# A fused adaLN block on one core: first and last slots ordered by pair, and filler products left out

**Trace summary.** One profiled execution on the slowest core, in us unless ns is written; L12 is line 12 of the kernel. 1 busy time (PEld: TensorE's weight loads), 2 busy tenths in 40 slices (PEclk: granted clock), 3 DMA queues, 4 the chain that ended last, 5 costly groups with the idle time before them and its releaser, 6 DMA issues.

```text
span 379.9 us, 7536 instructions
## 1 busy us (share of the span) xinstructions
PE 350.4 (92%) x2211; PEld 307.8 (81%) x2211; DVE 314.9 (83%) x1059; ACT 284.1 (75%) x592; POOL 284.0 (75%) x257
## 2 busy tenths in 40 slices
PE   2987899999999999999999999989999998988789
PEld 1636788889999998889999999979998987876666
DVE  4578667799999998889898999889997888888840
ACT  3346878888999898879898898969887885645430
POOL 6012646499988898879887988699887986887861
PEclk9989999999999999999999999999999999999999
DMA  7702011201122302141213121311222111200101
GB/s 248 282 16 87 3 41 29 111 30 48 42 76 80 118 17 69 58 140 55 73 55 140 56 71 56 139 57 45 72 70 85 59 38 39 100 32 28 49 35 55
DMA packets 13646, 27.58 MB, mean 73 GB/s; under 512 B 1515, under 2 KB 3870, under 8 KB 13606
## 3 DMA queue, kind: packets, MB, share of 16 engines
q1 hardware_dynamic: 12934, 26.55, 20.4%
q10 hardware_dynamic: 544, 0.52, 0.4%
q0 software_dynamic: 128, 0.03, 0.0%
HBM read 18.66 MB, written 8.45 MB: 71 GB/s over the span
## 4 chain that ended last, share of the span: by engine, by line
PE 35%; DVE 26%; DMA 13%; issue 10%; POOL 7%; ACT 6%; SPq 2%; DVEq 0%; POOLq 0%; ACTq 0%
DMA xin<-in_L_attn_x_dram 10%; PE b_y L926 6%; PE b_k L926 6%; PE b_f L926 4%; PE b_q L926 4%; PE b_g L986 4%; PE b_g L932 3%; DVE b_y L1345 3%; DVE stats L1238 3%; DVE late L1355 2%; DVE stats L1324 2%; DVE q_t L1317 2%; DVE late L1412 2%; POOL t L462 2%; DVE stats L1364 2%
## 5 line engine op out<-in xcount | busy, mean ns | idle before, releaser
L986 PE MATMUL b_g<-kn,xn 128*128 128x256 f32 x256 | 60.7, 380 | 0.0
L926 PE MATMUL b_y<-m_sb,q_t 128*128 128x256 f32 x232 | 59.7, 380 | 0.0
L577 ACT ACTIVATE late<-late,shift,rstd 128x256 f32<-128x256 f32 x64 | 35.0, 594 | 26.4 <-DVE shift L1288 26.1
L428 POOL TENSOR_TENSOR kn<-kk,rstd 128x512 f32<-128x512 f32 x32 | 33.9, 1061 | 25.7 <-DVE rstd L1281 25.6
L420 POOL TENSOR_TENSOR h_lo<-h,h_hi 128x512 fp32r<-128x512 f32 x28 | 36.1, 1288 | 21.3 <-ACT h_hi L619 20.7
L986 PEld LDWEIGHTS b_g<-kn,xn 128*128 128x128 f32 x256 | 46.3, 190 | 5.2
L440 POOL TENSOR_TENSOR late<-xin,bc 128x512 f32<-128x512 f32 x32 | 41.1, 1285 | 10.9 <-DMA bc<-bc_rows 10.9
L447 POOL TENSOR_TENSOR late<-late,bc 128x512 f32<-128x512 f32 x32 | 41.1, 1283 | 4.3 <-ACT late L577 3.5
L462 POOL TENSOR_TENSOR t<-late,inv 128x512 fp8e4<-128x512 f32 x32 | 33.6, 1050 | 12.0 <-DVE inv L1395 11.9
L926 PEld LDWEIGHTS b_y<-m_sb,q_t 128*128 128x128 f32 x232 | 39.6, 190 | 3.0
L454 POOL TENSOR_TENSOR late<-late,bc 128x512 f32<-128x512 f32 x32 | 40.9, 1278 | 0.5
(11 more groups left out here) (168 smaller groups left out, 1079.7 us busy)
## 6 DMA issues: line engine op xcount, KB each, us to landing
xin<-in_L_attn_x_dram SPq DMA_DIRECT2D x32, 256.0 KB, 3.8
out_dram<-late SPq DMA_DIRECT2D x32, 256.0 KB, 2.0
bc<-bc_rows SPq DMA_DIRECT2D x8, 768.0 KB, 4.5
late<-in_L_wmod_dram SPq DMA_DIRECT2D x1, 1024.0 KB, 7.9
v_bc<-v_rows_d SPq DMA_DIRECT2D x8, 128.0 KB, 3.6
late<-in_L_wmod_dram SPq DMA_DIRECT2D x1, 512.0 KB, 5.3
w_in<-in_L_attn_Wk_dram ACTq DMA_DIRECT2D x1, 256.0 KB, 2.8
w_in<-in_L_attn_Wq_dram ACTq DMA_DIRECT2D x1, 256.0 KB, 3.1
```

Source lines behind the costliest of these rows:

```text
L428: g.tensor_tensor(kn[:, r % 2].rearrange("p t (h i) -> p (t h) i", i=HD), kk[:, r % 2].rearrange("p (h i) -> p h i", i=HD), rstd[:, (r + C ...
L577: last = a.activation(dst[t], source[t], ACT.Identity, bias=shift[:, c % 2, j + t:j + t + 1], scale=rstd[:, c % 2, j + t:j + t + 1])
L926: return mm(dst, lhs, rhs, start=False, stop=last, is_transpose=is_transpose, skip_group_check=True)
L986: last = mm(bank_g[:, m * D:(m + 1) * D], xn[:, r % 4, t, m * P:(m + 1) * P], kn[:, r % 2, t], start=(r % PPB == 0 and t == 0 and m == 0), ...
```

**Starting point.**

| | us |
|---|---|
| median of three runs | 382.15 (379.61 to 385.05) |
| the profiled execution's own time | 381.63 |
| its span | 379.9 |
| TensorE busy | 350.4 (92%) |
| TensorE weight loads | 307.8 (81%) |
| VectorE busy | 314.9 (83%) |
| ScalarE busy | 284.1 (75%) |
| GpSimd busy | 284.0 (75%) |
| mean granted TensorE clock | 0.996 |

**Reference program.**

```
mod = silu(c) @ wmod                       # 8 x 6 x 256: sa ca ga sb cb gb
ga, gb = sign * max(|.|, 0.25)
h = layernorm(x) * (1 + ca) + sa
q, k = elu(h @ Wq + bq) + 1, elu(h @ Wk + bk) + 1
k = k / sqrt(sum over the head of k*k + eps);   v = h @ Wv + bv
attn = (q k^T) v, per head
x = x + ga * (layernorm(h + attn @ Wo + bo) * gamma + beta)
h2 = layernorm(x) * (1 + cb) + sb
x = x + gb * (mx_quantize(h2) @ mx_quantize(W_ffn)^T + b_ffn)   # blocks of 32, fp6 grid
```

**Change tried.** The lists for the first slots and for the draining slots are written out, operation by operation, in an order of their own for each engine; slots 14 to 25 keep one list that is the same as before. The operations themselves are the same, save these: the pair 31 puts its y products into bank b_g0, free once the matrix of the last batch but one is done with (m_ready), where it used b_k and waited for x1 of pair 29; keep_clock and its 64 products are gone; the two halves of m_product share one start flag; each transpose names what it waits for before it writes its bank; and four operations of VectorE wait explicitly for the reader of what they overwrite.

```diff
-        y_banks = {NPAIR - 4: b_k, NPAIR - 3: b_q, NPAIR - 1: b_k}
+        y_banks = {NPAIR - 4: b_k, NPAIR - 3: b_q, NPAIR - 1: b_g0}
         y_free = {NPAIR - 4: ("k_ready", NPAIR), NPAIR - 3: ("q_ready", NPAIR),
-                  NPAIR - 2: ("x1_ready", NPAIR - 4), NPAIR - 1: ("x1_ready", NPAIR - 3)}
+                  NPAIR - 2: ("x1_ready", NPAIR - 4), NPAIR - 1: ("m_ready", BATCH - 1)}
...
@@ gpsimd
-            def end_slot(s):
-                s.pair(normalised_k, 1)
-                s.per_batch(gated_weight, 5)
-                s.pair(quantised, 8)
-                s.pair(dequantised, 8)
-                s.per_batch(gated_weight_low, 8)
-                s.pair(h_low, 0)
-                s.pair(h2_scaled, 7)
-                s.pair(h2_shifted, 7)
-                s.pair(x_plus_shift, 5)
...
+            h2_scaled(26); h2_shifted(26); x_plus_shift(29); quantised(26); h2_scaled(27); h2_shifted(27)
+            dequantised(26); x_plus_shift(30); quantised(27); h2_scaled(28); h2_shifted(28); dequantised(27)
+            x_plus_shift(31); h2_scaled(29); quantised(28); h2_shifted(29); dequantised(28); h2_scaled(30)
+            gated_weight_low(7); quantised(29); h2_shifted(30); dequantised(29); quantised(30); h2_scaled(31)
+            h2_shifted(31); dequantised(30); quantised(31); dequantised(31)
...
@@ tensor
-            def keep_clock(n):
-
-                pe.wait_ge(S["m_ready"], BATCH)
-                for _ in range(n):
-                    mm(b_g0[:], ident_r[:], w_hi[:, 0], start=True, stop=True)
...
-                    last = mm(b_g[bb][:, m * D:(m + 1) * D], kv_t[:, m], wo_sb[:, m], start=True, stop=True)
+                    last = mm(b_g[bb][:, m * D:(m + 1) * D], kv_t[:, m], wo_sb[:, m], start=(m == 0), stop=True, skip_group_check=True)
...
-            def end_slot(s):
-                s.pair(project_k, 2)
-                s.pair(project_f, 11)
-                keep_clock(8)
-                s.pair(project_y, 7)
-                if s.n > LAST + 3:
-                    keep_clock(8)
-                s.pair(transpose_xd, 10)
-                s.pair(transpose_x, 1)
-                s.per_batch(kv_product, 7)
-                s.pair(project_q, 4)
-                s.pair(accumulate_g, 3)
-                s.per_batch(m_product, 7)
...
+            modulation_columns(); open_k(); transpose_x(0); gate_rows(); project_k(0); open_q()
+            transpose_x(1, ("h_ready", 1)); project_q(0); project_k(1); v_row(); open_y()
...
+            for s in range(14, 26):
+                slot(s)
...
+            transpose_xd(24, ("xd_lo_ready", 24)); m_product(7); project_q(31); project_y(28); project_f(24)
+            transpose_xd(25, ("xd_lo_ready", 25)); project_y(29); project_f(25); project_y(30)
+            transpose_xd(26, ("xd_lo_ready", 26)); project_y(31); project_f(26)
+            transpose_xd(27, ("xd_lo_ready", 27)); project_f(27); transpose_xd(28, ("xd_lo_ready", 28))
+            project_f(28); transpose_xd(29, ("xd_hi_ready", 29)); project_f(29)
+            transpose_xd(30, ("xd_hi_ready", 30)); project_f(30); transpose_xd(31, ("xd_hi_ready", 31))
+            project_f(31)
...
@@ vector
+                    dve.wait_ge(S["x_moments"], p)
...
+                    dve.wait_ge(S["y_moments"], p)
...
+                    dve.wait_ge(S["res_ready"], p - 3)
...
+                    dve.wait_ge(S["x1_moments"], p)
```

More of the change, by code:

```diff
@@ L30, in reused @@
 def reused(pair, depth):
-    return not isinstance(pair, int) or pair >= depth
+    return pair >= depth
 def adaln_block(nc, x, wq, bq, wk, bk, wv, bv, wo, bo, gamma, beta, w_ffn, b_ffn, c, wmod, out):
@@ L226, in adaln_block, with live @@
         wait_carrier = sem("wait_carrier")
[L228 to L271, removed]
+        def live(pair):
+            return 0 <= pair < NPAIR
         wf_flat = wf[:].rearrange("p c k -> p (c k)")
@@ L310, in store_rows, with load_rows @@
                 sp.dma_start(bc_dram, bc_src[:].rearrange("b r d -> b (r d)")).then_inc(setup["bc_dram"], 16)
[L312 to L334, removed]
+            def load_rows(b):
+                bb = b % 2
+                r = b * PPB
                 if reused(b, 2):
@@ L339, in load_rows @@
                     sp.wait_ge(setup["bc_dram"], 16)
-                src = bc_dram[b:b + 1, :] if isinstance(b, int) else bc_dram[bass.ds(b, 1), :]
+                src = bc_dram[b:b + 1, :]
                 sp.dma_start(bc[:, bb].rearrange("p r d -> p (r d)"), src.to_broadcast([P, 6 * D])
                              ).then_inc(bc_loaded[bb], 16)
[L344 to L358, removed]
+            def load_x(p):
+                sp.wait_ge(S["xs_ready"], p - RING + 1)
+                sp.dma_start(xin[:, p % RING], x_pairs[p]).then_inc(x_loaded[p % RING], 16)
@@ new lines, in load_v_row, with store @@
+            def load_v_row(b):
+                bb = b % 2
+                if reused(b, 2):
+                    sp.wait_ge(S["v_placed"], b - 1)
+                else:
+                    sp.wait_ge(setup["v_dram"], 16)
+                src = v_dram[b:b + 1, :]
+                sp.dma_start(v_bc[:, bb], src.to_broadcast([P, D])).then_inc(v_loaded[bb], 16)
+            def store(p):
+                sp.wait_ge(S["res_ready"], p + 1)
+                sp.dma_start(out_pairs[p], res[:, p % 2]).then_inc(out_stored[p % 2], 16)
@@ L539, in end_slot @@
[L539 to L550 removed]
+                x_plus_shift(s - 5)
@@ new lines, in slot @@
+                h_low(s)
+                quantised(s - 8)
+                dequantised(s - 8)
+                h2_scaled(s - 7)
+                normalised_k(s - 1)
+                h2_shifted(s - 7)
+                if (s - 8) % PPB == 0:
+                    gated_weight_low((s - 8) // PPB)
+                if (s - 5) % PPB == 0:
+                    gated_weight((s - 5) // PPB)
+            bias_rows(); h_low(0); h_low(1); normalised_k(0); h_low(2); h_low(3); normalised_k(1); normalised_k(2)
@@ L630, in seed_k, with normalised_x, exp_k @@
                              k_bias[:].unsqueeze(1).to_broadcast([P, PAIR, D]), ACT.Copy).then_inc(S["k_seeded"], 1)
-            def exp_k(at):
-                p = at.p
+            def normalised_x(p):
+                act.wait_ge(S["x_shift_ready"], p + 1)
+                if reused(p, 4):
+                    act.wait_ge(S["g_done"], p - 3)
+                normalised([xn[:, p % 4, t] for t in range(PAIR)],
+                           [xin[:, p % RING, t] for t in range(PAIR)], N_X, p).then_inc(S["xn_ready"], 1)
+            def exp_k(p):
                 act.wait_ge(S["k_psum"], p + 1)
@@ L704, in seed_f, with xd_high, columns @@
                 a.activation(b_f[:].rearrange("p (t d) -> p t d", t=PAIR),
-                             bc[:, (r // PPB) % 2, B_F:B_F + 1].to_broadcast([P, PAIR, D]), ACT.Copy).then_inc(S["f_seeded"], 1)
-            def columns(at):
-                b, bb = at.b, (at.r // PPB) % 2
-                if isinstance(b, int) and b == 0:
+                             bc[:, (p // PPB) % 2, B_F:B_F + 1].to_broadcast([P, PAIR, D]), ACT.Copy).then_inc(S["f_seeded"], 1)
+            def xd_high(p):
+                act.wait_ge(S["xdt_psum"], p + 1)
+                if reused(p, 1):
+                    act.wait_ge(S["f_psum"], p)
+                whole = p >= NPAIR - PPB
+                a.activation((xd_t[:] if whole else xd_hi[:]).rearrange("p c t -> p (c t)"), b_tr[:], ACT.Copy
+                             ).then_inc(S["xd_hi_ready"], 1)
+            def columns(b):
+                bb = b % 2
+                if b == 0:
                     act.wait_ge(setup["cs_t"], 1)
@@ L840, in _ @@
-            run(act, start_slot, first_slot, slot, last_slot, end_slot, 10)
+                if (s - 8) % PPB == 0:
+                    gated_weight_high((s - 8) // PPB)
+                if (s - 1) % PPB == 0:
+                    columns((s - 1) // PPB)
+                exp_q(s - 5)
+                normalised_x1(s - 9)
+                seed_y(s - 7)
+                if (s - 7) % PPB == 0:
+                    copy_m((s - 7) // PPB)
+                exp_k(s - 2)
+                xd_high(s - 10)
@@ new lines, in slot @@
+                normalised_x(s - 1)
+                seed_q(s - 4)
+                k_squared(s - 2)
+                make_h(s - 1)
+                seed_f(s - 10)
+                if (s - 6) % PPB == 0:
+                    g_copied((s - 6) // PPB)
+                h_high(s - 1)
+                logs(s)
+                guesses(s)
+                seed_k(s - 1)
+            logs(0); h_high(0); guesses(0); high_weights(); logs(1); guesses(1); normalised_x(0); columns(0)
+            seed_k(0); make_h(0); normalised_x(1); h_high(1); exp_k(0); seed_q(0); make_h(1); k_squared(0)
@@ new lines, in _ @@
+            guesses(12); exp_q(8); seed_k(11); seed_f(3); normalised_x1(4); seed_y(6); exp_k(11); xd_high(3)
```

(150 more changed lines are left out.)

819 lines of the change are left out of this document (285 added, 534 removed).

**Predicted.** The prediction took the end as bounded by a chain alternating between engines, the middle by TensorE. Its sum: 382.15 - 5.5 - 1.7 - 1 - 2 + 1.2, about 373 us, range 366 to 380 us.

**Outcome.** New time over old: 0.9854, so faster.

The changed kernel takes 377.11 us (median of four runs, 374.35 to 378.17) where the kernel before takes 382.09 us (379.61 to 385.05): ratio 0.9854, 95% interval 0.9808 to 0.9899. It is faster by about 1.5%, some 5 us. Single runs of the unchanged kernel also differ by the clock that they got: of eleven further ones the six with a mean granted clock of 0.991 or less took 382.97 to 384.78 us, the four with 1.000 took 379.58 to 382.11 us.

What follows compares the result with a forecast made beforehand.

Steps and rivals of the forecast that it cites:

- faster by over 2%: Whole kernel: the change makes it faster than the kernel before by more than 2%, chance 0.60.
- within 2%: Whole kernel: the time stays within 2% of the kernel before, chance 0.35.
- That the middle keeps its order and gives nothing: Middle of the kernel, TensorE busy almost throughout: order kept, so no change in time.
- The 5.5 us from GpSimd's new order at the end: Last 60 us: another pair's work fills GpSimd's seven waits for VectorE's inverse, 7.5 us; about 5.5 us back.
- The 2 us from the first slots: Start: TensorE idles 2.55 and 1.83 us, granted clock 0.83 in the first stretch; new order may regain 2 us.
- The terms of the fillers: End: leaving out filler products saves 1.7 us for the last ones and 1 us for those ahead of y products.
- that of the clock: End: without fillers TensorE's clock may fall to 1.2 GHz, doubling the last transposes and eight products once; costs 1.2 us.
- The way to the slower side: Last 40 us: half clock throughout doubles TensorE's some 19 us of useful work into the bound, order gains nothing; about 386 us.

**Why the prediction was right in its direction, and where its steps missed.**

The forecast was 373 us with a range of 366 to 380 us and faster as the likeliest side; the kernel took 377.11 us. The time lies in the range, but "faster by over 2%" had been given 0.60, and the measured 1.5% falls to "within 2%" at 0.35. The sum named the wrong places.

**The main cause.** Two parts of the change give 1.1% of the 1.5%: the filler products left out, and SyncE's new list, in which the loads of x no longer wait behind stores whose output comes late. Leaving the 64 unread products out of the kernel before, and nothing else, gives a ratio of 0.9941 (0.9901 to 0.998). Giving it SyncE's new list, and nothing else, in which the load of x is issued a slot earlier, gives 0.9948 (0.9907 to 0.9988). Both together give 0.9891 (0.9828 to 0.9953). By the medians alone it is 0.9973, 0.9967 and 0.9908, and 0.9870 for the whole change: each part alone is then about 0.3%, and both together are again the larger part. The remaining 0.4% is smaller than these intervals, and no run shows its source. With the old order of the first slots put back, the changed kernel had 0.9868 (0.9824 to 0.9913) where it has 0.9854, with the old order of the end 0.9853 (0.9809 to 0.9897).

**That the middle keeps its order and gives nothing was wrong.** It holds for the lists of the compute engines alone. SyncE's list had been written out to the end, and its loads moved. Before, a load of x stood behind a store that waits for the output of the pair twelve before it, and was issued some 0.4 us after it (173.60 us after 173.22 us), 5.1 to 8.2 us after its own condition was met; VectorE then waited 9.7 us for x between 150 and 300 us, nine times. With the new SyncE list alone 0.4 us of those were left. The Trainium skill's page "Trainium Architecture — The Big Picture", section "Inside one NeuronCore", says that each engine has an instruction stream of its own and that they synchronize through semaphores alone; the traces agree, and add what follows for SyncE: one stream is also one order, so that a load waits with the store that stands before it. Only about 2 us of the 9.3 us came through: VectorE's waits turned mostly into waits for ScalarE (from 2.4 to 8.1 us), and TensorE had been busy 145.8 us of those 150 us already.

**The 5.5 us from GpSimd's new order at the end was wrong; none of it shows.** With the old order of the end put back into the changed kernel it took 376.47 us (ratio 0.9853, against 0.9854; quotients of the medians 0.9894 and 0.9870); the intervals would hide about 1.7 us. The prediction had taken GpSimd's wait for VectorE's inverse, 7.5 us in seven times, as time of which 5.5 us could be had back by putting another pair's work into it, and counted nothing for what that work is put ahead of or waits for itself. Against the old order of the end, the wait from pair 21 to pair 31 fell only from 9.4 to 8.1 us. Two things took that back. First, GpSimd's new list takes the addition to x (x_plus_shift) of pairs 27 and 28 before it quantises pair 24, and that of pair 28 waits 3.15 us for the rows of the last batch; pair 24 is quantised at 319.1 us, where the old order does it at 312.1 us. The pairs after it do come faster, 45.7 us for seven in place of 51.5 us, so that 1.2 us of the delay is left at pair 31. Second, the longest wait for the inverse is new, 2.77 us ahead of the last pair, and comes from VectorE's list: VectorE stands in the output sum of pair 29 until its products at half clock, 3.75 us, are done, and only then takes the block maximum of pair 31.

**The 2 us from the first slots was too high.** The mean granted clock of 0.83 in the stretch from 20 to 30 us is gone and TensorE is busy 9.75 us there in place of 7.45 us. Yet counted by pair 6, which is quantised at 138.8 us where it was 137.9 us, nothing of it has arrived; from 60 to 70 us TensorE is busy 7.90 us where it was 9.63 us, and between 40 and 80 us VectorE has a new wait of 3.0 us for the v row's DMA. With the old order of the first slots the changed kernel took 377.78 us, 0.7 us more, which is within the intervals.

**The terms of the fillers were about right together; that of the clock was too small.** The prediction counted 2.7 us for the fillers (1.7 on the last ones, which held the last transposes and ended at 379.66 us, after the last output had landed, and 1 on those ahead) and 1.2 us against it for the clock, 1.5 us net. Leaving them out alone gave 0.6%, about 2.2 us, with 0.8 to 3.8 us in the interval. In that kernel the last transposes and products take 4.90 us at half clock against 2.59 us, so the clock costs 2.3 us and not 1.2 us. In the changed kernel it costs elsewhere: the last ones run at the full clock (0.60 and 1.97 us), and it is those of pairs 29 and 30 ahead of them that take 3.75 and 3.52 us. That fillers don't pay here is shown from the other side: 64 put back into the changed kernel took it to 380.02 us with the clock at 1.00 throughout, as the last sixteen held the transposes for about 3.7 us; 48, without those, took 376.3 us (0.9878 against 0.9854), no gain: the products of pair 29 took 1.97 us again, but began 2.1 us later. In the granted clock of all these runs only the two levels 1.00 and 0.50 occur; the Trainium skill's page "TensorE: Matmul & The Clock Gate", section "What's actually happening", names the same two, 2.4 and 1.2 GHz.

**The way to the slower side did not come.** It was that the half clock would fill the last 40 us, double TensorE's 19 us of useful work there and make it the bound, for about 386 us; but 38 us still fit into the 40 us, so its own figures don't give that time. With the old order of the end put back, and no fillers, the clock was at half for the last 21.5 us, and that kernel was as fast as the changed one. By then the pairs come every 6.3 us (transposes at 353.36, 359.66, 365.95 us) and TensorE needs only 4.9 us of them even at half clock. There the slow products cost once, at the very end.

**What to carry to other kernels.**

Read every engine's list in a diff, the DMA issuer's too: a load behind a store in one list inherits the store's wait, and a trace shows it as loads that are always issued right after stores, with a compute engine waiting for them. When work is moved into an engine's waits, look at what it is moved ahead of and at what it waits for itself, before the wait is counted as recoverable: here one load of rows that came late, 3.15 us, was more than the 1.3 us of waits that were filled. Fillers that keep TensorE's clock are worth what the half clock costs on the path, here 2.3 us for the last item, and they must not stand between an input that is ready and its products.

**What the runs showed that had not been expected.**

- A list that helps a little alone can cost much more when it is taken away from lists that were made with it. SyncE's new list gave the kernel before 0.5%, and its loss cost the changed kernel 392.8 us against 377.11 us, about 4%. In that trace the clock was at half from 64.8 to 71.6 us and from 255.9 to 262.7 us, where every other trace of this case has the full clock. Ahead of the first VectorE waits 6.7 us for a v row, ahead of the second 5.9 us for x; TensorE stands still for 5.3 us up to 66.4 us and for 5.0 us up to 256.9 us.
- The clock was at half for the last 21.5 us (353.3 us on) in one kernel and, up to its last product, only from 350.1 to 353.5 us in another (with 48 fillers), and their times are 376.47 and 376.3 us. How long the clock is low says little of what it costs.
- Profiled runs of like kernels differ by up to 1.3 us in the first x statistics (5.44 and 6.71 us). The rows of the fifth batch, for which GpSimd waits, landed 4.0 to 6.1 us after their issue in the ten traces, which no edit aimed at. Both are as much as some effects sought here: stages are better compared by the time between two pairs than by their places, and a gain of a microsecond is not shown by one pair of traces.
